# Unread transposes on TensorE ahead of the first loads and in its holes, in a four-layer graph network on eight cores

## The diff under test

TensorE waits for the identity alone and transposes it 36 times into the first bank of the x ring, and waits for the first loads after that. A new part "k" with 13 steps is put into TensorE's list of turns. Each step waits until the bank that the next job of its ring will get is free, and transposes the identity into it as often as its word says (b48: 48 times into the bank of ring b); it signals nothing, and the next job overwrites the bank. That makes 125 more transposes. The other turns of TensorE stay in their order, and the other engines' lists are as before.

```diff
+FILLERS = "b7 b8 x2 b3 x3 x3 b48 x11 x3 x2 x6 x19 x10"
 STAGES = {...
+          "k": [("fill", n) for n in range(len(FILLERS.split()))],
...
-PARTS = tuple((p, b) for p in STAGES for b in range(1 if p == "w" else B))
+PARTS = tuple((p, b) for p in STAGES for b in range(1 if p in "wk" else B))
...
     "pe":
-        "2a0 1w0 2a0 1a1 1a0 3a1 3a0 1a1 2a0 2a1 1w0 3a1 2g0 2w0 2g0 1y0 1w0 1g0 3y0 2w0 2g1 1g0 2w0 1g1 1w0 1p0 1g0 "
-        "1p0 1g1 1p0 1w0 1g0 1p0 1y1 1h0 1g0 3p0 1h0 1p0 1y1 1g0 1h0 1p0 1g0 2p0 2y1 1p0 1g0 1h0 2p0 1g1 2p0 2h0 1g1 "
-        "2h0 1g1 2f0 1g1 5f0 1h1 1f0 1g1 4f0 1g1 1f0 1h1 1g1 1h1 2u0 1g1 5u0 1b0 1h1 3u0 2h1 1o0 1b0 2h1 2o0 1u0 1f1 "
+        "2a0 1w0 1k0 2a0 1a1 1a0 1a1 1k0 2a1 3a0 1a1 2a0 2a1 1w0 3a1 2g0 2w0 2g0 1y0 1w0 1g0 3y0 2w0 2g1 1g0 2w0 1g1 "
+        "1w0 1p0 1g0 1p0 1g1 1p0 1w0 1g0 1p0 1y1 1h0 1g0 2p0 1k0 1p0 1h0 1p0 1y1 1g0 1k0 1h0 1p0 1g0 2p0 2y1 1k0 1p0 "
+        "1g0 1h0 2p0 1g1 2p0 1k0 2h0 1g1 2h0 1g1 1k0 2f0 1g1 5f0 1h1 1k0 1f0 1g1 1f0 1k0 2f0 1k0 1f0 1g1 1f0 1h1 1k0 "
+        "1g1 1h1 1k0 2u0 1g1 5u0 1b0 1h1 3u0 1k0 2h1 1o0 1b0 2h1 2o0 1u0 1f1 1u0 1f1 2u0 1o0 2f1 1b0 2o0 1f1 2u0 1f1 "
...
@@ fillings
+        elif stage == "fill":
+            yield [("fill", h, 0)]
@@ place_jobs
-            name = ring_of(part, b, key[0])
+            name = FILLERS.split()[key[1]][0] if part == "k" else ring_of(part, b, key[0])
             turn, k = divmod(filled[name], len(rings[name]))
             jobs[(part, b) + key] = Job(*rings[name][k], turn + 1)
-            filled[name] += 1
+            filled[name] += part != "k"
@@ block.tensor
+            pe.wait_ge(s_id, 2)
+            for _ in range(36):
+                pe.transpose(rings["x"][0][0][:, 0:P], ident[:, :], ident[:, :])
             pe.wait_ge(s_early, 16 * N_EARLY)
-            pe.wait_ge(s_id, 2)
...
+            def fill(n):
+                job = jobs["k", 0, "fill", n, 0]
+                free(job)
+                for _ in range(int(FILLERS.split()[n][1:])):
+                    turn(job, 0, ident[:, :])
+                yield
```

More of the change, by code:

```diff
@@ L913, in steps @@
                         yield from value_bias()
+                    elif stage == "fill":
+                        yield from fill(h)
                     elif stage == "qk":
```

## The computation

```python
x = _layernorm(x + _L0_gnn_ref(x, adj, W, a))                 # one head, leaky-relu scores, output next to h
x = _layernorm(x + _L1_gnn_ref(x, adj, Wq, bq, ..., Wo, bo))  # 8 heads, q.k softmax attention
x = _layernorm(x + _L2_gnn_ref(x, adj, W, a_src, a_dst))      # one head of 256
x = _layernorm(x + _L3_gnn_ref(x, adj, W_heads, a_heads, W_out, a_out, w1, b1, w2, b2, ...))

# the attention of layers 0, 2 and 3 (twice in 3: four heads, then the output head), with the slope of each
Wh = h @ W
e = leaky_relu(Wh @ a_src + (Wh @ a_dst).T)
out = softmax(where(adj > 0, e, -inf)) @ Wh
# layer 3 ends with elu, a feed-forward of two products, a residual and a layer norm of its own
```

## The kernel as it stood

| what | value |
|---|---|
| time, median of 2 runs | 346.76 us (346.07 to 347.44) |
| the profiled execution: its own time | 347.19 us |
| its span on the slowest core (core 6) | 345.0 us (all cores: 340.4 to 345.0) |
| mean granted TensorE clock, per core | 0.969 to 0.978 |
| TensorE busy | 297.7 us (86%), 1610 matmuls |
| VectorE busy | 216.9 us (63%) |
| ScalarE busy | 205.3 us (60%) |
| longest waits of TensorE | 8.3 us (first loads), 6.7 us (normalised x of layer 2) |

### Its profile

How to read it: one execution, slowest core, us unless ns; L and a number is a source line. 1 busy time by engine, 2 the same in 40 slices (tenths; PEclk the granted TensorE clock), 3 DMA queues, 4 the chain that set the end, 5 groups by cost and what they waited for, 6 DMA issues and landing times.

```text
span 345.0 us, 4931 instructions; the slowest of 8 cores (340.4 to 345.0 us)
## 1 busy us (share of the span) xinstructions
PE 297.7 (86%) x1610; PEld 207.0 (60%) x1610; DVE 216.9 (63%) x551; ACT 205.3 (60%) x465; POOL 32.7 (9%) x35
## 2 busy tenths in 40 slices
PE   0869999987882979698999999899999999998770
PEld 0859766554351647365675666588585855876650
DVE  0137549888888898977857475626537273608265
ACT  1397135888772597476646992358887763226720
POOL 0111010000031000103000000200000005101122
PEclk9999999999997699989999999999999999999995
DMA  6899005235525656657521313004051440000001
GB/s 167 275 312 301 29 2 119 43 86 121 123 60 125 138 123 155 134 128 176 122 65 41 83 29 92 0 2 106 15 124 23 100 110 14 0 30 2 30 0 62
DMA packets 29721, 31.67 MB, mean 92 GB/s; under 512 B 3840, under 2 KB 27648, under 8 KB 29312
## 3 DMA queue, kind: packets, MB, share of 16 engines
q1 hardware_dynamic: 29696, 31.35, 36.5%
HBM read 9.32 MB, written 1.05 MB: 30 GB/s over the span
## 4 chain that ended last, share of the span: by engine, by line
PE 29%; issue 14%; DVE 5%; ACT 1%; POOL 1%; POOLq 0%; DVEq 0%
PE s_ring L728 8%; PE b_ring L798 8%; PE b_ring L718 4%; PE s_ring L785 3%; PE x_ring L940 2%; PE x_ring L647 2%; PE x_ring L930 1%; PE b_ring L647 1%; DVE ob L1385 1%; DVE STe L1364 1%; DVE ob L1462 1%; PE b_ring L694 1%; DVE STd L1364 0%; DVE STg L1364 0%; DVE ob L1377 0%
## 5 line engine op out<-in xcount | busy, mean ns | idle before, releaser
L798 PE MATMUL b_ring<-ptb,whb 128*128 128x512 f32 x128 | 56.3, 593 | 0.0
L1009 ACT ACTIVATE Zg<-Zg,GQ 128x512 f32<-128x512 f32 x48 | 34.2, 714 | 24.0 <-DVE GQ L1259 23.9
L1272 DVE STREAM_TRANSPOSE Sg<-Zg 128x512 f32<-128x512 f32 x56 | 37.0, 692 | 5.3 <-DMA ptg<-Sg 3.9
L798 PEld LDWEIGHTS b_ring<-ptb,whb 128*128 128x128 f32 x128 | 23.9, 190 | 27.1 <-issue 25.8
L1259 DVE CUSTOM_DVE_ANT_1 Zg<-s_ring,mask 128x512 f32<-128x512 f32 x48 | 30.7, 682 | 7.6 <-PE s_ring L814 7.6
L718 PE MATMUL b_ring<-W,xtb 128*128 128x258 f32 x128 | 32.0, 395 | 0.1
L728 PE MATMUL s_ring<-W,ht 128*128 128x258 f32 x128 | 28.9, 380 | 0.0
L718 PEld LDWEIGHTS b_ring<-W,xtb 128*128 128x128 f32 x128 | 23.9, 195 | 7.5 <-issue 3.2
L1248 DVE CUSTOM_DVE_ANT_1 Zb<-Zb,mask 128x512 f32<-128x512 f32 x24 | 15.6, 689 | 17.6 <-ACT Zb L978 17.5
L728 PEld LDWEIGHTS s_ring<-W,ht 128*128 128x128 f32 x128 | 24.0, 190 | 3.9 <-issue 0.5
L1034 ACT ACTIVATE ex<-ht 128x1024 f32<-128x1024 f32 x8 | 8.4, 1054 | 16.3 <-issue 8.3
(11 more groups left out here) (195 smaller groups left out, 581.0 us busy)
## 6 DMA issues: line engine op xcount, KB each, us to landing
ptg<-Sg SPq DMA_DIRECT2D x96, 128.0 KB, 2.7
ptb<-Sb SPq DMA_DIRECT2D x48, 128.0 KB, 2.7
W<-w_dram SPq DMA_DIRECT2D x2, 1024.0 KB, 13.4
ptb<-Sg SPq DMA_DIRECT2D x16, 128.0 KB, 2.7
xb<-x_dram SPq DMA_DIRECT2D x2, 512.0 KB, 7.3
Zb<-adj_dram SPq DMA_DIRECT2D x1, 1024.0 KB, 8.6
ht<-w3t_dram SPq DMA_DIRECT2D x1, 1024.0 KB, 10.4
ht<-w4t_dram SPq DMA_DIRECT2D x1, 1024.0 KB, 14.2
```

What stands on the lines that cost most here:

```text
L798: last = pe.matmul(job.bank[:, :], whb[:, h % 2, j, k * P:(k + 1) * P], back_pt("b", b, h)[:, :, :, j, :].rearrange("p a t r -> p t a r"), ...
L1009: act.activation(z, z, ACT.Exp, bias=GQ[:, q % 2, g:g + 1], scale=-1.0, accum_out=zs1[:, t, HG * m + g:HG * m + g + 1]).then_inc(probs["g" ...
L1272: dve.transpose(S[p][:, half, :, tile].rearrange("p c j r -> p c (j r)"), by_c(Z[p][:, t])).then_inc(turned(p, n, t)[0], 1)
```

## Timing with the edit

Change in run time: -0.8%.

| | before | after |
|---|---|---|
| time, median | 346.3 us (10 runs) | 343.84 us (11 runs: ten from 342.40 to 344.24, one of 368.92) |
| ratio | | 0.992, 95% interval 0.9901 to 0.994 |
| profiled execution: time, span of the slowest core | 347.19 us, 345.0 us | 342.71 us, 340.6 us |
| TensorE busy, matmuls | 297.7 us, 1610 | 311.9 us, 1771 |
| mean granted clock, per core, profiled execution | 0.969 to 0.978 | 0.989 to 0.994 |

The kernel became 0.8% faster: 346.3 x 0.008 = 2.8 us, between 2.1 and 3.4 us. The profiled execution of before was one of the slower ones and that of after one of the faster ones, so the spans differ by more (4.4 us) than the times do.

The account below looks back on a forecast made before the run. Bound by a latency chain through TensorE, ScalarE and VectorE up to about 160 us, then TensorE alone; 2.3 + 1.8 + 0.9 - 0.9 = 4.1 us less gave 342.5 us, range 338.8 to 346.3 us.

Parts of the forecast that it names:

- the overrun: Hole at 142 us and short holes of smaller fillers: transposes outlast the hole by 0.6 and perhaps 0.3 us, 0.9 us lost.
- the start: Until some 15 us TensorE runs at about half speed; warm, transposes lose 0.9 and projection 1.8 us, 2.3 us counted.
- The cost of the 36 themselves: Before the first loads: from about 1.5 us they end near 8 us, where the loads land; no loss in the sum.
- the first large hole: 6.67 us hole at 106 us: 48 transposes fit and keep the clock up; 1.8 of 3.2 us counted.
- the second: 1.83 us hole at 142 us: clock falls to 0.57 over 4 us, 1.7 us of work lost, 0.9 counted.
- The share that counts: Behind the hole at 106 us: VectorE is busy nearly all that time, so 1.8 of 3.2 us counts.
- the 19: Transposes in the hole at 142 us: they need 2.5 us and overrun the hole by 0.6 us.
- The small fillers: Smaller fillers elsewhere: they cost perhaps another 0.3 us where their hole is short.

## Afterwards

### Why the prediction was right, and which of its terms were off

**The direction, the size of the whole and the range held.** Forecast were 342.5 us, by a sum of 4.1 us less, within 338.8 to 346.3 us; measured were 343.84 us, 2.8 us less (ratio 0.992, interval 0.9901 to 0.994). The sum, however, was made of terms of which two were missing, one was over three times too large, and one, the overrun, did not show; that they cancelled in part is luck.

**The main cause is the start: TensorE is at full rate when the first data arrives.** The prediction read from durations, and against the recorded clock, that TensorE ran at half rate until about 15 us: eight transposes took 1.97 us at 8.3 us and 1.04 us later. That was right. With the 36 transposes ahead the first eight take 1.04 us, the first projections 2.03 us instead of 3.80, and the stretch from the first transposes of data to the first scores of layer 1 is 2.89 us shorter in the mean of eight cores; 2.3 us were counted, and 2.7 us taken for the whole. The kernel with those 36 transposes alone reached a ratio of 0.9914 (0.9885 to 0.9942), as good as the whole change. On cores whose clock was not held back its mean span is 2.7 us (+- 0.4) under that of the kernel before, against 3.0 us (+- 0.4) for the whole change. Not all of the 2.7 us is the warm start: 72 fulfilled waits in the place of the 36 transposes, which add instructions but no work, won 0.7 us (+- 0.5), by another way that is told below. That TensorE is slow at its first work and fast behind other work fits what the Trainium skill says in "TensorE: Matmul & The Clock Gate", Part 1, that "the default state is throttled, and activity releases the throttle"; 130 waits in the same place, which are instructions but no activity of the array, left the first eight transposes at 1.94 us.

**The cost of the 36 themselves was put at nothing.** The prediction placed their end near 8 us, "where the loads land". The end was right, 7.4 to 8.4 us, but the loads were taken from the slowest core alone: before, they landed at 5.74 to 8.32 us. So most cores begin later than they could: 0.97 us in the mean, 1.55 us on core 0 (5.78 to 7.33). The net gain of the start is 2.89 - 0.97 = 1.92 us. It probably costs less in the metric, since the two slowest cores of before were those with the latest loads (8.13 and 8.32 us). A further part is held back by a load that had been hidden: on core 0 TensorE now waits 1.17 us for the second graph's x. And the gain is not on every core of every run: with the 36 alone, timed a second time, on three of six such cores the clock fell again behind a wait of 1.2 to 1.8 us for that load, and the stretch took 35.83 to 36.50 us, as before.

**The holes were over-sized.** The prediction counted 1.8 us for the first large hole and 0.9 us for the second, less 0.9 us of overrun: 1.8 us. Measured were 0.50 us from layer 2's input to layer 3's input of graph 0, and 0.76 us up to the end (0.50 + 0.17 + 0.09). What the prediction said of the clock was right: it fell after the hole at 106 us and after the one at 142 us, and with the fillers it does not; behind the first hole the eight transposes take 1.64 us instead of 2.21, the scores 1.14 instead of 2.09 and the projections 3.84 instead of 4.68, 2.4 us together where 3.2 were counted. Most of that difference is the transposes, 0.57 us where 1.1 were counted: they cannot shrink to the 1.04 us of others, since VectorE writes their input in four steps over 1.38 us while they run.

The share that counts was wrong. VectorE was busy 3.90 us of the 4 us from 108 and 4.00 of the 4 us from 112, and what it did not wait for could not be given back. Its one wait that went away is the one for the projections, 0.65 us in the mean of the eight cores before (0 to 1.2) and none after. On the three cores where the clock had come back early (0.86 to 1.00 between 4 and 6 us behind the first transposes) this wait was 0 to 0.2 us, and the stretch to layer 3's input took 30.76 to 30.79 us, as in the kernel after (30.71 to 30.93); on the other five it was 0.6 to 1.2 us and the stretch 31.23 to 31.83 us. So the first hole is worth from nothing to about 1 us on a core, by when the clock would have come back without it. With the 48 transposes taken out of the change, and all else kept, the clock fell again and the stretch became 0.57 us longer; the kernels with the 36 transposes or the 72 waits alone, where it also falls, took 30.50 to 30.83 us on nine of sixteen cores whose clock was not held back. In the mean span the 125 transposes in the holes add 0.4 us (+- 0.3) to the 36, where 1.8 us were forecast; without the 48 it is 1.0 us (+- 0.4) above that of the whole change, and where the part beyond the 0.57 us arises stays open.

The overrun of 0.9 us did not show where the trace can tell it. Before and after, the transposes of layer 2's input start 0.55 to 0.56 us after VectorE begins to write it, and those of layer 3's input 0.55 to 0.56 us before and at most 0.67 us after. So the 48 held nothing up, and the 19, forecast to overrun by 0.6 us, at most 0.1 us. The small fillers were not timed by themselves.

**One microsecond came from where nobody looked.** Between the first scores of layer 1 and layer 2's input the changed kernel is 1.06 us faster. Before, VectorE's block transpose waited 0.8 to 1.3 us for a block move on seven of eight cores, while an instruction load fell into the burst of moves; on core 0 moves took 3.5 us instead of 2.6. With 72 fulfilled waits in place of any transpose, the wait was gone (0.2 us on one core), the stretch took 66.6 to 66.9 us on six of eight cores, as in the changed kernel, and the mean span fell by 0.7 us (+- 0.5); with 130 such waits the stretch took 66.6 to 66.8 us on seven of eight. The instructions that the change adds shift the loads; what they do is of no matter. Shown by this is that adding instructions removes the wait. That the shifted instruction load is the cause fits its place on each core, but was not shown by itself; how a load would delay the wait, by sharing the DMA engines or the sequencer that issues the moves, was not separated. The ratio with the 72 waits, 0.9986 (0.9945 to 1.0027), neither proves nor excludes 1 us.

**The sum again:** 1.92 (start) + 1.06 (instruction loads, with falls of the clock on single cores on both sides) + 0.76 (holes and the rest) = 3.7 us between the mean spans of the two profiled executions, of which 2.8 us are seen in the median times. The rest is the difference between single executions and medians.

### What to carry to other kernels

When TensorE has nothing to do before the first loads land, idle transposes bring it to full rate for the first dependent steps; look at the earliest load of any core before choosing how many, since those that end behind it hold real work back (here 0.97 us in the mean; fewer than 36 were not run). In a later hole the same filling is worth only what the other engines were waiting for: read their waits for TensorE in the windows behind the hole before counting TensorE's lost time. And when a change adds instructions, compare stretches that it does not touch as well: a control that adds as many instructions without work separates the two. It must be short enough to end ahead of the loads: 72 waits did, 130 did not and cost 1.3 us.

### What was unexpected of the hardware

The recorded clock reads 1.00 from the first microsecond, while the durations show half rate until some 15 us. The Trainium skill warns in "TensorE: Matmul & The Clock Gate", section "Seeing it yourself", that trace events of the clock gate have been observed to be unreliable and should be cross-checked; here the records before the first change of clock call for that check, and the durations are the other reading.

The clock also fell without any hole before it. On core 7 after, TensorE is busy without a gap when it drops at 53 us; windows:

```profile
52.00:53.00 1.00, 1.00 (x8) 0.96 (x8) 1.00 (x3) 0.41 (x1) 0.00 (x0) 0.97 0.84 193
53.00:54.00 1.00, 1.00 (x2) 0.33 (x1) 1.00 (x3) 0.48 (x3) 0.00 (x0) 0.50 0.90 201
...
56.00:57.00 1.00, 1.00 (x7) 0.75 (x5) 0.39 (x1) 0.68 (x2) 0.00 (x0) 0.82 0.27 79
```

Four projections take 3.52 us there (1.95 us on core 0) and the stretch 1.1 to 1.4 us more than on the others (68.12 against 66.67 to 67.03). What ran ahead were 16 matmuls of two columns each, from 50.81 to 52.7 us. Before, cores 2 and 5 show the same fall (0.50 from 56 to 58 us), and so do single cores of the kernels with the 36 transposes, the 72 waits or the 130 waits alone. Why it meets one core and not another in the same schedule stays open; the change's fillers do not prevent it.

A wait that was already fulfilled took TensorE's sequencer about 55 ns, by the 130 that lasted from 1.53 to 8.74 us.
